# Attention plus mixture-of-experts on one core: four PSUM banks for the first scores, weight splitting moved to GpSimd, and a new task order

## The diff under test

- Until the first expert unit, the tasks `q`, `k`, `v`, `mx` and `mT` rotate over four PSUM banks (the two score banks and the still unused `pg` and `pu`), and no longer over two. The first `g` waits until the early ones are read.
- VectorE makes the low part of one weight chunk (it was three); GpSimd makes the other eight, among them the two chunks of 128x2048. TensorE, ScalarE and two DMA issues have new waits on these low parts.
- The small weights are loaded as tasks of their own; the 1 MB load of `wd_sb` is apart from the others and comes later.
- Fillers stand at listed tasks: 122 and the 8 at the start, 130 in all. 54 of them come before the first `mx`.
- All position tables are new. The first `g` of batch 0 moves from place -4.08 to -7.72, the second from -0.71 to -3.76.

```diff
-SPLIT_BY_DVE = 3
+SPLIT_BY_DVE = 1
+IN_PROBS = 3
...
 EXPERTS_FIRST = {
-    "g": (-4.08027, -0.7142, 2.16914, 3.78319, 4.70295, 5.34951, 5.89059, 6.75715, 7.39695, 9.10637, 9.89454,
...
+    "g": (-7.71962, -3.75993, -1.26215, 1.57304, 3.57105, 5.06651, 6.15921, 7.53673, 8.27023, 9.14757, 9.67395,
...
 WEIGHTS = {
-    "wld": (-64.01188, -52.11215, -47.6205, -47.46299, -43.9597, -41.25746, -39.6625, -37.09062, -28.57236,),
-    "chunk": (-56.67708, -47.11707, -46.76868, -44.70277, -41.27095, -41.0331, -35.30701, -33.30581,
-        -24.97616,),
+    "wld": (-73.03014, -70.58467, -59.221, -53.83362, -51.28348, -48.30618, -42.33886, -35.36201, -16.36613,),
+    "chunk": (-61.00797, -58.80807, -58.2557, -58.25561, -55.1748, -33.84821, -33.84811, -24.31278, -13.34744,),
+    "wsm": (-68.77748, -51.15561,),
 }
...
-FILL = dict(mx=1, st=1, tk=1)
-FILL_BEFORE, FILL_START = 8, 62
+FILL_BEFORE = 8
+FILLS = {("q", 0, 0): 6, ("mx", 0, 0): 48, ("mx", 0, 4): 1, ("mx", 0, 5): 1, ("mx", 0, 6): 1, ("mx", 0, 7): 1,
...
+    ("x1T", 0, 0): 4, ("mx", 1, 30): 4, ("router", 0, 0): 1, ("pv", 1, 0): 1, ("st", 1, 14): 1, ("st", 1, 15): 3,
+    ("st", 1, 18): 3, ("coefT", 0, 0): 4}
...
-        max_out = sb("max_out", [P, 2, S], BF16)
+        max_out = sb("max_out", [P, 4, S], BF16)
...
+        early = sum(t[0] in BANK_SM for t in ALL.tasks[:ALL.tasks.index(("g", 0, SHARED))])
+        early_bank = (sm_bank[0], sm_bank[1], pg, pu)
+        def sm_banks(seg, task):
+            return 4 if seg.nth(BANK_SM, task) <= early else 2
         def sm_of(seg, task):
-            return sm_bank[seg.nth(BANK_SM, task) % 2]
+            many = sm_banks(seg, task)
+            return early_bank[seg.nth(BANK_SM, task) % many]
...
-                    if kind == "rs" and (n, i) == (0, 1):
+                    if kind == "wsm" and i == 0:
                         for dst, src in small:
                             sp.dma_start(dst[:, :], src).then_inc(w_in, 16)
+                    if kind == "wsm" and i == 1:
+                        sp.dma_start(wd_sb[:, :], Wd[:, PAIRS // 2 * D:]).then_inc(wdown_in, 16)
...
+                        if n == 0 and i < 2:
+                            sp.wait_ge(lo_done, CHUNKS - SPLIT_BY_DVE)
...
+            half_units = PAIRS // 2 + 1
+            low_ready = {("g", 0, 1): 2, ("g", 0, half_units): 4, ("u", 0, half_units): 6, ("d", 0, 1): CHUNKS - 1}
...
-                    fill(head.get(before, 0))
-                    before = task = (kind, n, i)
+                    task = (kind, n, i)
+                    fill(FILLS.get(task, 0))
...
-                        bank_free(pe, seg, sm_free, BANK_SM, task, banks=2)
+                        bank_free(pe, seg, sm_free, BANK_SM, task, banks=sm_banks(seg, task))
...
+                    if (kind, n, i) in low_ready:
+                        pe.wait_ge(lo_done, low_ready[kind, n, i] + 1 - SPLIT_BY_DVE)
                     if kind == "g":
...
+                        if (n, i) == (0, 0):
+                            pe.wait_ge(sm_free, early)
...
                             act.wait_ge(waiting_free, SPLIT_BY_DVE)
+                            if IN_PROBS > SPLIT_BY_DVE:
+                                act.wait_ge(lo_done, IN_PROBS - SPLIT_BY_DVE)
```

More of the change, by code:

```diff
@@ L76 @@
 FIRST = {
[L77 to L81, removed]
[15 rows of a table removed]
[L97 to L112, removed]
@@ L113 @@
-    "c": (0.31178, 2.1134,),
+    "ld": (-98.98199,),
+    "q": (-65.02654,),
+    "qsplit": (-63.5019, -62.36457,),
+    "k": (-61.82854,),
+    "ksplit": (-61.73835, -61.19927,),
[14 rows of a table added]
+    "mask": (-44.88515, -43.76775, -41.49554, -38.67596, -33.74197, -33.55488, -33.38458, -33.19089, -30.6625,
+        -30.12747, -24.92016, -24.92006, -24.91996, -23.02856, -14.55473, -14.5297,),
+    "pv": (-33.49154, -27.07046, -23.56669, -19.3612,),
+    "ot": (-28.50144, -26.86776, -20.40289, -18.1239,),
+    "on": (-28.46684, -26.20338, -20.02856, -17.81838,),
@@ new lines @@
+    "ldtok": (-19.13407,),
+    "attT": (-15.28357,),
+    "oproj": (-14.25678,),
+    "ln": (-13.90868, -13.90858, -13.51592,),
+    "x1": (-12.2883, -12.26694, -12.17377, -12.14469,),
+    "x1T": (-11.73157,),
+    "router": (-10.74773,),
+    "tk": (-11.44867, -11.44857, -11.44847, -11.44517, -11.11322, -11.11312, -10.7248, -9.67646, -9.37991, -8.76273,
+        -7.65939, -7.14984, -6.6232, -6.6231, -6.623, -5.82193, -5.81175, -5.63498, -5.54867, -5.43621,),
+    "coefT": (-3.92281,),
+    "c": (-2.8811, -2.8428,),
@@ L114 @@
 }
 SECOND = {
[L116 to L120, removed]
[16 rows of a table removed]
[L137 to L152, removed]
+    "ld": (-84.97008,),
@@ new lines @@
+    "q": (-79.35862,),
+    "qsplit": (-76.14767, -68.41602,),
+    "k": (-68.39773,),
+    "ksplit": (-64.93527, -60.52082,),
[14 rows of a table added]
+    "mask": (-45.90926, -44.72265, -44.72255, -44.65232, -43.37618, -40.72703, -40.57664, -40.51231, -30.97931,
+        -25.24572, -25.22654, -23.55838, -15.22419, -15.00907, -14.63459, -14.57824,),
+    "pv": (-42.47904, -35.70915, -21.06372, -13.54032,),
+    "ot": (-40.86494, -30.13426, -18.78853, -12.85313,),
+    "on": (-40.13004, -23.62239, -18.49865, -10.91944,),
@@ new lines @@
+    "ldtok": (-35.74906,),
+    "attT": (-10.35234,),
+    "oproj": (-9.79661,),
+    "ln": (-8.02258, -8.02248, -7.83043,),
+    "x1": (-7.05732, -7.05722, -7.05712, -7.05702,),
+    "x1T": (-6.63555,),
+    "router": (-5.78846,),
+    "tk": (-5.60449, -5.60439, -5.59382, -5.21422, -5.21412, -5.07344, -5.07334, -5.07324, -4.96736, -4.39673,
+        -4.24641, -3.95433, -3.45096, -3.45086, -2.54428, -2.5197, -1.46955, -0.98558, -0.71938, -0.47544,),
+    "coefT": (0.27722,),
+    "c": (0.57513, 2.17635,),
@@ L153 @@
 }
 THIRD = {
[L155 to L159, removed]
[14 rows of a table removed]
[L174 to L182, removed]
-    "x1": (-8.33928, -7.91404, -7.04669, -7.03104,),
-    "x1T": (-6.4881,),
-    "router": (-5.23271,),
-    "tk": (-4.8126, -4.72586, -4.68918, -4.54065, -4.47772, -4.42232, -4.37245, -4.16264, -3.94934, -3.93785,
-        -2.88377, -2.71506, -2.51908, -2.41415, -1.7989, -1.18049, -0.87096, -0.52153, -0.2783, -0.11999,),
-    "coefT": (0.70899,),
-    "c": (0.93334, 1.02101,),
+    "ld": (-89.25339,),
@@ new lines @@
+    "q": (-70.36667,),
+    "qsplit": (-68.8347, -67.09911,),
+    "k": (-65.24664,),
+    "ksplit": (-61.56626, -61.56616,),
[14 rows of a table added]
+    "mask": (-41.55781, -38.88612, -38.23564, -38.23554, -31.61895, -31.61885, -31.42674, -31.37798, -27.70266,
+        -23.40274, -19.89563, -18.79811, -14.05187, -13.67141, -12.65366, -12.6354,),
+    "pv": (-37.76902, -29.84581, -21.39509, -13.53194,),
+    "ot": (-36.43898, -25.84661, -20.25129, -13.04941,),
+    "on": (-33.32311, -25.65129, -14.01517, -11.67498,),
@@ new lines @@
+    "ldtok": (-14.78914,),
+    "attT": (-11.97143,),
+    "oproj": (-10.81791,),
+    "ln": (-10.687, -10.25853, -9.56842,),
+    "x1": (-9.18916, -8.38009, -7.99256, -7.07826,),
+    "x1T": (-6.11587,),
+    "router": (-5.48569,),
+    "tk": (-5.36466, -5.36456, -5.07487, -5.00646, -4.88518, -4.80626, -4.80616, -4.80606, -4.62509, -4.48917,
+        -4.48907, -3.34753, -3.21276, -3.21266, -2.70015, -1.58433, -1.44459, -0.85388, -0.44771, -0.44761,),
+    "coefT": (0.29521,),
+    "c": (1.97733, 2.14579,),
@@ L190 @@
 }
 STEADY = {
-    "ld": (-75.95255,),
-    "q": (-64.02251,),
-    "qsplit": (-63.53979, -63.39836,),
-    "k": (-62.9349,),
-    "ksplit": (-62.63113, -62.11568,),
[16 rows of a table removed]
-    "mask": (-43.19914, -41.84626, -40.39353, -38.17691, -36.03149, -33.48653, -31.77551, -31.17291, -24.77763,
-        -24.63435, -24.2455, -21.5746, -17.32341, -16.13265, -15.08713, -14.24359,),
-    "pv": (-37.13106, -29.65257, -21.45296, -13.66889,),
-    "ot": (-36.60995, -27.754, -18.27495, -12.08712,),
-    "on": (-36.24056, -25.97932, -15.03547, -10.23036,),
@@ L218 @@
-    "ldtok": (-11.19142,),
-    "attT": (-9.83394,),
-    "oproj": (-9.21356,),
-    "ln": (-9.03805, -8.98291, -8.7871,),
-    "x1": (-8.25232, -7.77493, -7.30484, -7.17522,),
-    "x1T": (-6.49053,),
-    "router": (-5.66765,),
-    "tk": (-5.47949, -5.38842, -5.15663, -5.08333, -4.70332, -4.45947, -4.43236, -4.03075, -3.81736, -3.39613,
-        -3.27078, -2.98905, -2.8924, -2.37553, -2.21263, -1.75239, -1.24051, -1.11705, -0.72756, -0.44141,),
-    "coefT": (0.24595,),
-    "c": (1.00056, 1.13375,),
+    "ld": (-68.58715,),
@@ new lines @@
+    "q": (-63.73402,),
+    "qsplit": (-63.27234, -63.27224,),
+    "k": (-63.17278,),
+    "ksplit": (-62.37311, -62.34771,),
[14 rows of a table added]
+    "mask": (-42.11181, -41.17273, -39.50596, -38.36407, -31.49683, -31.04171, -30.92913, -30.92903, -26.66077,
+        -25.00633, -23.87938, -23.54817, -14.40303, -14.40293, -13.77651, -13.49981,),
+    "pv": (-37.34493, -29.61078, -21.09798, -13.60429,),
+    "ot": (-36.24616, -28.77385, -18.01413, -12.0881,),
```

(73 more changed lines are left out.)

## The program it belongs to

```python
def layer(x):                                     # x: (8, 512, 128)
    q, k, v = heads(x @ Wq.T), heads(x @ Wk.T), heads(x @ Wv.T)
    s = where(causal, q @ k.T * 8 ** -0.5, -inf)
    x = layernorm(x + merge(softmax(s) @ v) @ Wo.T)
    score = sigmoid(x @ router_w.T)               # 64 experts in 8 groups
    sfc = score + e_bias
    keep = the 4 groups with the largest sum of their two best sfc
    top = the 8 best experts by sfc in the kept groups
    coef = 2.5 * score[top] / (sum(score[top]) + 1e-20)
    moe = sum over experts e of (silu(x @ Wg[e]) * (x @ Wu[e]) * coef[:, e]) @ Wd[e]
    shared = silu(x @ SWg) * (x @ SWu) @ SWd
    return layernorm(x + moe + shared)
```

## The kernel as it stood

| | before |
|---|---|
| time, median of 3 runs | 956.91 us |
| the profiled execution's span | 952.6 us |
| TensorE busy, share of the span | 98% |
| VectorE busy | 79% |
| GpSimd busy | 63% |
| ScalarE busy | 49% |
| first expert matmul starts at | 118.6 us |

### One profiled run, no edit

How to read it: one execution, slowest core, us unless ns; L and a number is a source line. 1 busy time by engine, 2 the same in 40 slices (tenths; PEclk the granted TensorE clock), 3 DMA queues, 4 the chain that set the end, 5 groups by cost and what they waited for, 6 DMA issues and landing times.

```text
span 952.6 us, 16050 instructions
## 1 busy us (share of the span) xinstructions
PE 932.2 (98%) x5008; PEld 581.8 (61%) x5008; DVE 750.5 (79%) x2374; ACT 462.6 (49%) x866; POOL 598.4 (63%) x651
## 2 busy tenths in 40 slices
PE   8899999999999999999999999999999999999996
PEld 3355566666666666666666666675666666666664
DVE  5776887799877997799967997699967996578664
ACT  3355455455555545555555545555545555533221
POOL 2342247775777657775767757776667767775653
PEclk9799999999999999999999999999999999999998
DMA  8552154334534253433534254242633323242431
GB/s 292 159 167 67 50 176 146 113 104 136 181 96 135 92 184 126 136 114 96 192 115 136 84 179 138 94 136 73 211 117 113 114 88 95 87 162 82 138 129 56
DMA packets 64340, 121.70 MB, mean 128 GB/s; under 512 B 6656, under 2 KB 36224, under 8 KB 63744
## 3 DMA queue, kind: packets, MB, share of 16 engines
q1 hardware_dynamic: 64256, 120.67, 39.6%
HBM read 98.37 MB, written 22.02 MB: 126 GB/s over the span
## 4 chain that ended last, share of the span: by engine, by line
PE 85%; DVE 9%; issue 2%; DMA 2%; ACT 1%; SPq 0%; POOL 0%; POOLq 0%; DVEq 0%; ACTq 0%
PE acc L879 12%; PE ob L820 7%; PE sm L790 7%; PE st L808 7%; PE pu L749 6%; PE pg L749 5%; PE pg L751 5%; PE pg L750 5%; PE pu L750 5%; PE pu L751 5%; PE acc L745 4%; PE acc L864 2%; PE acc L866 2%; PE acc L865 2%; PE ob L832 2%
## 5 line engine op out<-in xcount | busy, mean ns | idle before, releaser
L993 POOL TENSOR_TENSOR hid<-hid,coef_b 128x512 f32<-128x512 f32 x240 | 309.5, 1290 | 134.7 <-DVE hid L1250 106.0
L1182 DVE CUSTOM_DVE_ANT_0 max_out<-sm,causal_sb 128x128 bf16<-128x128 f32 (+3 forms) x512 | 236.1, 486 | 60.6 <-PE sm L790 58.6
L942 ACT ACTIVATE hid<-pg 128x512 f32<-128x512 f32 x243 | 145.3, 598 | 245.2 <-PE pg L751 236.6
L914 ACT ACTIVATE probs<-st 128x512 f32<-128x512 f32 (+1 forms) x384 | 192.5, 525 | 75.8 <-PE st L808 74.1
L1241 DVE SCALAR_TENSOR_TENSOR hid<-hid,pg 128x512 f32<-128x512 f32 x243 | 165.8, 682 | 51.1 <-ACT hid L942 50.8
L997 POOL TENSOR_TENSOR hid_lo<-hid,hid_hi 128x512 fp32r<-128x512 f32 x112 | 144.0, 1285 | 75.7 <-ACT hid_hi L949 75.3
L1250 DVE TENSOR_TENSOR hid<-hid,pu 128x512 f32<-128x512 f32 x235 | 160.3, 682 | 30.0 <-PE pu L751 27.8
L979 POOL TENSOR_SCALAR_AFFINE_SELECT probs<-probs 128x256 f32<-128x256 f32 x256 | 97.8, 408 | 75.3 <-ACT probs L914 75.3
L790 PE MATMUL sm<-k_stack,q_stack 72*128 72x128 bf16 (+3 forms) x512 | 132.8, 307 | 3.7 <-DMA k_stack<-k_rows_dram 1.9
L749 PE MATMUL pg<-x_hi,wg_hi 128*128 128x512 f32 x240 | 127.7, 532 | 0.3 <-DVE hid L1241 0.2
L808 PE MATMUL st<-q_stack,k_stack 96*128 96x512 bf16 (+3 forms) x512 | 125.9, 304 | 0.2
(11 more groups left out here) (161 smaller groups left out, 1295.4 us busy)
## 6 DMA issues: line engine op xcount, KB each, us to landing
coef_b<-coef_dram SPq DMA_DIRECT2D x128, 512.0 KB, 3.9
q_rows_dram<-qk_parts SPq DMA_DIRECT2D x24, 384.0 KB, 4.1
k_rows_dram<-qk_parts SPq DMA_DIRECT2D x24, 384.0 KB, 3.5
q_stack<-q_rows_dram SPq DMA_DIRECT2D x64, 144.0 KB
k_stack<-k_rows_dram SPq DMA_DIRECT2D x64, 144.0 KB
xT_sb<-in_xT SPq DMA_DIRECT2D x8, 256.0 KB, 3.8
y<-in_x SPq DMA_DIRECT2D x8, 256.0 KB, 3.9
out<-out_sb SPq DMA_DIRECT2D x8, 256.0 KB, 2.6
```

Source lines behind the costliest of these rows:

```text
L914: act.activation(probs[:, h % HG, at:at + wide], st_bank[i % 2][:, 0:wide], ACT.Exp, scale=C ** -0.5).then_inc(exp_done, 1)
L942: act.activation(hid_of(n, i), gate_bank(n, i)[:, :], ACT.Tanh, scale=0.5).then_inc(tanh_done, 1)
L993: pool.tensor_tensor(hid_of(n, i), hid_of(n, i), coef_b[:, half % 2, j, :], ALU.mult)\
L1182: last = dve.tensor_tensor_reduce(out=max_out[:, seg.nth(BANK_SM, task) % 2, col:col + wide], in0=sm_of(seg, task)[:, col:col + wide], in1 ...
```

## On the chip

Change in run time: -1.7%.

The kernel after takes 940.3 us (median of 4 runs, 939.34 to 942.21), against 957.63 us for the kernel before in the same session: a ratio of 0.9831, with a 95% interval of 0.9809 to 0.9852. That is 17.3 us less. The profiled spans, 952.6 and 940.5 us, differ by 12.1 us only. The execution whose profile is shown here took 942.21 us, 1.7 us more than its span and 1.9 us more than the median. With the same 1.7 us on its span, the profiled execution of the kernel before took about 954.3 us (an estimate), 3.3 us less than its median; 19 runs of it in one session took from 953.5 to 960.21 us. The two differences account for the other 5.2 us.

What follows compares the result with a forecast made beforehand. The prediction took TensorE to bound the kernel, with fillers on the chain ahead of the experts. Its terms, -22 + 6 - 1 = -17 us, gave 940 us, between 928 and 954.

Steps and rivals of the forecast that it cites:

- TensorE sets the time once experts run, and the new order changes nothing there, give or take 4 us: From 118.5 to 945 us: TensorE busy 820.48 of 826.50 us; new batch order counted as zero, give or take 4 us.
- 102 fillers at 0.215 us are 22 us, less 6 us of waits: Ahead of the experts: removing 102 fillers saves 22 us, with 6 us given back to waits for VectorE and ScalarE.
- if real work can close up: Ahead of the experts: condition for the full 22 us from removed fillers; the forecast said it can't quite.
- with the same work, VectorE is at 95% of a stage shortened by 20 us: Stage from 28.1 to 118.5 us: VectorE, busy 66.77 us (74%), would reach 95% with about 20 us cut.
- VectorE gains 4 us from the low parts that GpSimd takes over: Stage from 28.1 to 118.5 us: GpSimd takes over two low parts, so VectorE gains about 4 us.
- the start gains 1 us: First 28 us, DMA busy 0.90 of the time: moving the 1 MB load back may give 1 us.
- without fillers TensorE has gaps and its clock falls: Start: half clock over some 40 us costs about 20 us, low-part waiting 7 us, giving 962 us; slower's chance 0.12.

## Review

### Why the time came out as predicted, and where the reasons did not hold

Each step of the prediction stands in bold below, with what the runs showed behind it.

**The main cause.** Before the first expert matmul, TensorE ran filler matmuls between the tasks of the first attention, and these stood in the chain that sets the end. The change left 61 of 170 in the stage from the first score to the first expert matmul (102 taken out, seven moved behind it) and closed up the real work, so that stage fell from 95.8 to 74.1 us. The whole gain needs three parts together. With the old rule for the fillers put back the changed kernel took 951.78 us (11.5 of the 17.3 us gone). With two score banks instead of four it took 957.98 us (all gone). With four banks and fewer fillers, but in the old order with the old loads and splits, it took 957.91 us (nothing gained). In the kernel before, fewer fillers alone brought 2.6 us, and four banks alone nothing that can be measured.

**Predicted: TensorE sets the time once experts run, and the new order changes nothing there, give or take 4 us.** This held for the later batches. From the end of batch 0 to the last eviction the kernel takes 715.4 instead of 713.2 us, with the same busy time of TensorE. With the old rule for fillers, or with GpSimd held back, the changed kernel takes 711.8 and 712.0 us there, so the new order does not show as a loss. Batch 0's own experts took 4.2 us more, of which below.

**Predicted: 102 fillers at 0.215 us are 22 us, less 6 us of waits.** As a sum this came out: the prediction was 940 us, the measurement 940.3 us. That it came out so closely is partly luck: the stage ahead of the experts was to shrink by 22 - 6 = 16 us and shrank by 21.7 us, while everything else was to gain 1 us and lost 9.6 us (3.2 us at the start, 4.2 us in batch 0's experts and 2.2 us behind them, in the two profiles). As a cause it was half of the story. The step that failed is the one that priced the fillers by themselves and counted the four banks only as a help with the waits. Taken out of the kernel before, the fillers left a hole: TensorE's idle time from 20 to 118 us rose from 5.0 to 18.3 us, 8.4 us of it waiting for a score bank that VectorE still read. Two banks let TensorE be two score tasks ahead of VectorE and no more; then it waits, and with it all that stands behind in its order. In the old kernel the fillers covered waits that were there anyway. The prediction named the condition, "if real work can close up", but did not price it.

**Predicted: with the same work, VectorE is at 95% of a stage shortened by 20 us.** It is at 62.82 of 74.10 us, 85%. The work was not the same: between the first score and the first expert matmul VectorE was busy for 8.5 us less than before (71.35 to 62.82 us), as less of batch 1 was done by then, and 4.2 us came back behind it.

**Predicted: VectorE gains 4 us from the low parts that GpSimd takes over, and the start gains 1 us.** The 4 us were counted in the wrong place. In the kernel before, both low parts (2.27 and 2.29 us) started before the first scores:

```profile
12.41 2.27 DVE L1143 TENSOR_TENSOR wg_lo<-probs,wg_hi 128x2048 fp32r<-128x2048 f32 x1
21.57 2.29 DVE L1143 TENSOR_TENSOR wu_lo<-probs,wu_hi 128x2048 fp32r<-128x2048 f32 x1 [6.89 <-ACT wu_hi L895]
```

Both were done by 23.9 us, so they took nothing off VectorE's work in the stage from 28.1 us on, which was to be shortened. The start was wrong in sign: the first scores came 3.2 us later, at 26.0 instead of 22.8 us. The loads did become faster, by more than the 1 us: from the end of VectorE's last split of k to the first score it took 9.1 instead of 11.5 us. But that split ended 5.6 us later. GpSimd's subtraction for `wg_lo` (4.52 us from 11.78 us) ran beside VectorE's last split of k, and that instruction of VectorE took 4.38 us instead of 0.69 us; the store of k, the stack load and the first scores all wait for it. With GpSimd's instruction held back until VectorE had split q and k, the VectorE instruction took 0.69 us, the first scores started at 23.7 us, and the kernel took 936.62 us. The Trainium skill, page "SBUF — State Buffer", section "Who interferes with whom", says that a VectorE instruction with two SBUF inputs contends with a GpSimd instruction that reads SBUF, and that whichever starts first holds the shared ports to its end. By that rule this pair must collide, since both read two SBUF tensors, and the traces agree: VectorE's instruction ended at 16.85 us, just after GpSimd's at 16.30 us. The other 1.9 of the 5.6 us arose earlier: VectorE's first split started at 8.78 instead of 6.88 us, behind a first projection that started at 7.1 instead of 4.9 us, when the 14 instead of 8 fillers ahead of it were through. The changed kernel with the old rule for fillers, which also has 8 there, started the projection at 4.9 us and the first scores at 25.1 us, so the six fillers were worth about 0.9 us of the delay.

**Predicted as the way to end slower: without fillers TensorE has gaps and its clock falls.** It did not come about in the whole change: the granted clock from first score to first expert is 0.95 before and after. It did in the kernel with two banks, where gaps of 20.9 us and a clock of 0.91 took back all that the fillers had given.

What stays open is which part of the new order matters. The old order with four banks and fewer fillers, which gained nothing, waits for stack loads in eight places after 20 us, for 10.2 us in all, where the kernel after waits in two, for 7.5 us; it also waits for VectorE's `att` and for ScalarE's exponentials, which the kernel after hardly does. That these waits are the cause is read from the traces only. The old loads and splits went with the old order in that run, and were not tried apart.

### What to carry to other kernels

A filler on the critical chain is worth its own time only if the work behind it is ready; before pricing it, ask what the engine would wait for next, and give it the buffers and the order to run ahead. Parts of one change can be worth little or nothing alone and 17 us together, so test them by taking one away from the whole, and not only by adding one to the old kernel. When work is moved from VectorE to GpSimd, look at which VectorE instructions run beside it and what waits for them: here a subtraction with two SBUF inputs was held up for 3.7 us on the way to the first scores, and a cast with one input for 4.3 us where the first scores waited for something else.

### What the runs showed of the hardware

A GpSimd subtraction of 4.5 us stretched a VectorE subtraction of 0.69 us to 4.38 us, and, when it was held back behind that one, VectorE's next cast from 0.21 to 4.55 us. The profile counts this as VectorE busy time, not as a wait: only the duration of that one instruction beside that of its like (0.69 us for the split of q) gives it away.

The granted clock fell to half for a short stretch after TensorE had idled. In the kernel after TensorE did 0.22 us of work from 20 to 25 us, and from 25 to 30 us the granted clock was 0.50, which is 1.2 GHz:

```profile
20.00:25.00 5.00, 0.22 (x2) 0.00 (x0) 0.00 (x0) 0.20 (x1) 0.00 (x0) 0.87 0.94 307
25.00:30.00 5.00, 3.99 (x14) 1.92 (x15) 3.44 (x17) 1.93 (x2) 3.21 (x1) 0.50 1.01 320
```
